# A four-net GNN kernel: the side work of its plain stage on resident indices, and other orders in SyncE, VectorE and ScalarE

**Profiler page.** The page is one execution under the profiler, slowest core; times in us unless marked ns, Lnnn a source line. Parts: engine busy times, 40 slices in busy tenths (PEclk is TensorE's granted clock), DMA queues, the critical chain, the costliest instruction groups (busy, mean ns, idle before and its releaser), DMA issues. The chain is left out here.

```text
span 6874.6 us, 127291 instructions
## 1 busy us (share of the span) xinstructions
PE 4515.9 (66%) x28875; PEld 3780.7 (55%) x28950; DVE 3833.9 (56%) x13851; ACT 2953.7 (43%) x7261; POOL 3552.3 (52%) x4582
## 2 busy tenths in 40 slices
PE   4888888888878767887789986660281282183065
PEld 2666666666656666666778876660271172072064
DVE  5666666766654487335777777770360261162176
ACT  3666666666633233334567765550130031031043
POOL 3434343444457174714655757106556556656666
PEclk9899999999999966998899998875695596596566
DMA  2555444445444275535743334322232132132133
GB/s 81 158 162 160 164 166 165 163 171 173 163 127 116 80 202 166 141 103 157 216 122 101 114 99 134 93 81 55 55 105 62 49 104 69 44 104 76 46 109 91
DMA packets 1002697, 815.63 MB, mean 119 GB/s; under 512 B 103820, under 2 KB 836818, under 8 KB 1002616
## 3 DMA queue, kind: packets, MB, share of 16 engines
q1 hardware_dynamic: 908536, 650.27, 30.8%
q0 software_dynamic: 94080, 164.48, 9.3%
HBM read 359.28 MB, written 459.01 MB: 119 GB/s over the span
## 5 line engine op out<-in xcount | busy, mean ns | idle before, releaser
L864 POOL DMA_INDIRECT G<-table,idx_all x1568 | 1525.4, 973 | 1284.9 <-issue 669.2
L1435 PE MATMUL PS<-G,S 128*128 (+2 forms) x4312 | 857.6, 306 | 5.8 <-DMA G<-table,idx_all 1.7
L1435 PEld LDWEIGHTS PS<-G,S 128*128 128x128 f32 x4312 | 733.8, 221 | 56.5 <-issue 48.1
L864 POOL DMA_INDIRECT G<-table,idx_l x588 | 583.2, 992 | 338.7 <-issue 178.3
L1758 ACT ACTIVATE CR<-PS 65x128 f32<-65x128 f32 (+3 forms) x1078 | 289.2, 268 | 1017.2 <-PE PS L1435 1005.6
L1435 PE MATMUL PS<-CR,LO 97*128 97x128 f32 (+1 forms) x4312 | 658.7, 302 | 64.6 <-ACT CR L1758 64.6
L1432 PE MATMUL PS<-ident,ES 128*98 128x128 f32 x16 | 4.2, 421 | 1003.5 <-DVE ES L475 1003.5
L1435 PE MATMUL PS<-G,FS 128*65 (+2 forms) x3234 | 514.2, 299 | 215.0 <-DVE den L1367 100.6
L1435 PEld LDWEIGHTS PS<-CR,LO 97*128 97x128 f32 x4312 | 610.8, 218 | 77.3 <-ACT CR L1758 77.3
L475 DVE COPY ES<-G 128x392 f32<-128x392 f32 x4 | 2.1, 527 | 1018.0 <-DMA G<-table,idx_all 1018.0
L1432 PEld LDWEIGHTS PS<-ident,ES 128*98 128x98 f32 x16 | 2.6, 191 | 1004.7 <-issue 1004.6
(11 more groups left out here) (292 smaller groups left out, 11284.0 us busy)
## 6 DMA issues: line engine op xcount, KB each, us to landing
table<-G SPq DMA_DIRECT2D x392, 260.0 KB, 2.7
table<-G SPq DMA_DIRECT2D x392, 256.0 KB, 2.6
table<-RO SPq DMA_DIRECT2D x245, 256.0 KB
table<-RO SPq DMA_DIRECT2D x196, 260.0 KB
OWN<-table SPq DMA_DIRECT2D x196, 260.0 KB
XIN<-xrows SPq DMA_DIRECT2D x196, 256.0 KB
OWN<-table SPq DMA_DIRECT2D x147, 256.0 KB
xrows<-RB SPq DMA_DIRECT2D x147, 256.0 KB
```

The source lines that it names most:

```text
L864: g.indirect_dma_start(G[:, t, 0:w], None, TAB[s], bass.IndirectOffsetOnAxis(ap=idx[:, t:t + 1], axis=0)).then_inc(gat[t % 4].sem, 16)
L1435: return nc.tensor.matmul(o, l, r, start=start, stop=stop)
```

**Starting point.**

| what | before |
|---|---|
| median of 3 runs | 6893.03 us (6882.67 to 6896.57) |
| the profiled execution's own time | 6876.37 us |
| its span | 6874.6 us |
| PE busy | 4515.9 us (66%) |
| PE weight loads busy | 3780.7 us (55%) |
| DVE busy | 3833.9 us (56%) |
| ACT busy | 2953.7 us (43%) |
| POOL busy | 3552.3 us (52%) |
| DMA | 815.63 MB, mean 119 GB/s |

**Task.**

```python
edge_index = jnp.stack([src, dst])
h = jnp.maximum(_layernorm(x, axis=-1), 0.0)
x = x + gcn(h, edge_index, W1, b1, W2, b2)            # 128 -> 256 -> 128, self-loops
h = jnp.maximum(_layernorm(x, axis=-1), 0.0)
x = x + sage(h, edge_index, w1l, b1l, w1r, w2l, b2l, w2r)
h = jnp.maximum(_layernorm(x, axis=-1), 0.0)
x = x + edge_net(h, edge_attr_16, lin_w, edge_w1, ...)  # three layers with edge attributes
h = jnp.maximum(_layernorm(x, axis=-1), 0.0)
x = x + gat(h, edge_index, W_in, a_src_in, ...)         # four attention layers, two heads
return x
```

**Change tried.** GpSimd no longer copies indices and node values into slots: its transfers read `idx_dst`, `idx_src`, `idx_x`, `node_val` and `node_src` where they lie, its loop is written out over 49 turns, and the waits that guarded the slots are gone. SyncE's list for a block has another order, and the attributes of a turn are loaded in that turn. VectorE and ScalarE norm the gathered rows one block later in part, and ScalarE copies the turned attributes at another place.

```diff
 # SyncE
             def next_attributes(q):
-                if q is None or not q[2]:
+                if q is None or q[2]:
                     return
...
-                alone(sp, (e_split.sem, e_split.at(0, m, "rest1")))
-                load_attributes(m + 1)
+                alone(sp, (e_split.sem, e_split.last(0, m, "rest1")))
+                load_attributes(m)
             def plain(m, b):
                 q0, q1, q2, q3 = (earlier((m, 0, b), k) for k in range(4))
+                next_attributes(q0)
+                load_x(q0)
+                keep(q3, "t8", q_v[3], "r8", PR[8])
+                keep(q1, "t1", q_a[1], "g", PG[1])
+                keep(q2, "t3", q_a[2], "g", PG[2])
+                keep(q3, "t9", q_v[3], "r9", PR[9])
                 keep_x_norm(q3)
-                load_x(q0)
+                keep(q2, "t4", q_a[2], "rA", PR[4])
+                keep(q3, "t10", q_v[3], "r10", PR[10])
+                keep(q1, "t2", q_a[1], "t1", PR[2])
+                keep(q3, "t11", q_v[3], "r11", PR[11])
                 keep(q3, "out", q_v[3], "xf", PY)
-                keep(q3, "t3", q_a[2], "g", PG[2])
-                keep(q3, "t8", q_v[3], "r8", PR[8])
+                keep_attributes(q2)
                 keep_x(q0)
-                keep(q1, "t1", q_a[1], "g", PG[1])
-                keep(q3, "t11", q_v[3], "r11", PR[11])
-                keep(q2, "t4", q_a[2], "rA", PR[4])
-                next_attributes(q1)
-                keep(q3, "t9", q_v[3], "r9", PR[9])
-                keep(q1, "t2", q_a[1], "t1", PR[2])
-                keep(q3, "t10", q_v[3], "r10", PR[10])
-                keep_attributes(q2)
 # GpSimd (node_gather alike)
             def node_scatter(n):
                 for j in range(4):
-                    if not isinstance(n, int) or n:
-                        pool.wait_ge(n_sc[j], n * 16)
-                g.tensor_copy(idx_slot[:, 0:4], idx_dst[:, ds(n * 4, 4)]).then_inc(n_idx, 1)
-                g.tensor_copy(node_slot[:, :, :], node_val[:, ds(n * 4, 4), :]).then_inc(n_val, 1)
-                alone(pool, (n_idx, n + 1), (n_val, n + 1))
...
+                    t = 4 * n + j
+                    g.indirect_dma_start(NODE, bass.IndirectOffsetOnAxis(ap=idx_dst[:, t:t + 1], axis=0),
+                                         node_val[:, t, :], None, bounds_check=N - 1,
+                                         oob_is_err=False).then_inc(n_sc[j], 16)
+            def x_rows(m):
+                if m:
+                    pool.wait_ge(st_x.sem, st_x.at(0, m))
+                    pool.wait_ge(ad.sem, ad.at(0, m))
                 for j in range(4):
+                    t = 4 * m + j
                     g.indirect_dma_start(M[:, j, :], None, x,
-                                         bass.IndirectOffsetOnAxis(ap=idx_slot[:, 4 + j:5 + j], axis=0)
+                                         bass.IndirectOffsetOnAxis(ap=idx_x[:, t:t + 1], axis=0)
                                          ).then_inc(gat[j].sem, 16)
+            SCATTERED = (QUADS + 1) // 2
+            for m in range(QUADS):
+                x_rows(m)
+                cut_attributes(m)
+                if m == SCATTERED:
+                    for j in range(4):
+                        pool.wait_ge(n_sc[j], 16 * QUADS)
+                k = m if m < SCATTERED else m - SCATTERED
+                for n in ((2 * k, 2 * k + 1) if m < LAST else range(2 * k, QUADS)):
+                    if n < QUADS:
+                        (node_scatter if m < SCATTERED else node_gather)(n)
 # VectorE
                 out_bias(q3)
-                x_inverse(q1)
-                x_shift(q1)
+                x_stats(q1)
                 stats(q0, 1)
                 with_bias(q1)
+                x_aggr(q1)
                 aggregate(q0, 1)
...
                 aggregate(q1, 2)
-                x_stats(q0)
+                x_inverse(q1)
                 inverse(q1, 2)
+                x_shift(q1)
                 shift(q1, 2)
                 shift(q0, 1)
                 rows(q2, 8)
-                x_aggr(q0)
                 rows(q2, 9)
...
-            dve.wait_ge(n_cp, QUADS)
+            for j in range(4):
+                dve.wait_ge(n_g[j], 16 * QUADS)
 # ScalarE
                 sampled(q2)
-                attributes(q2)
                 turned(q1, 1)
                 layer(q3, 10)
-                x_norm(q1)
+                x_norm(q2)
                 hidden(q1)
                 root(q0, 1)
                 root(q2, 3)
                 rows_a(q2)
+                x_root(q1)
                 norm(q2, 3)
                 turned(q2, 3)
                 convolved(q1)
                 root(q1, 2)
                 layer(q2, 8)
                 norm(q1, 2)
+                attributes(q1)
                 layer(q2, 9)
-                x_root(q0)
                 turned(q1, 2)
                 norm(q0, 1)
```

More of the change, by code:

```diff
@@ L175, in gnn_program @@
         idx_slot = sb("idx_slot", [P, 8], i32)
-        node_slot = sb("node_slot", [P, 4, 2])
         S = sb("S", [P, 8, P])
@@ L293, in gnn_program @@
         e_st = sem("e_st")
-        n_idx = sem("n_idx")
-        n_val = sem("n_val")
         n_sc = [sem(f"n_sc{j}") for j in range(4)]
         n_g = [sem(f"n_g{j}") for j in range(4)]
-        n_cp = sem("n_cp")
         AGG = ("C1", "C2", "S1", "S2", "LA", "LB", "GA", "GZ")
@@ L305, in steps @@
             return Steps(sem(name), order, by, start)
-        idxed = steps("idxed", {"X": ("slots",)})
         gat = [steps(f"gat{j}", {k: ("rows",) for k in KINDS}, 16) for j in range(4)]
@@ L636, in next_attributes @@
             def next_attributes(q):
-                if q is None or not q[2]:
+                if q is None or q[2]:
                     return
                 m = turn_of(q)
-                if isinstance(m, int) and m == LAST:
+                if isinstance(m, int) and m == 0:
                     return
-                alone(sp, (e_split.sem, e_split.at(0, m, "rest1")))
-                load_attributes(m + 1)
+                alone(sp, (e_split.sem, e_split.last(0, m, "rest1")))
+                load_attributes(m)
             def plain(m, b):
                 q0, q1, q2, q3 = (earlier((m, 0, b), k) for k in range(4))
+                next_attributes(q0)
[4 more added lines that the diff above has]
+                keep(q3, "t9", q_v[3], "r9", PR[9])
                 keep_x_norm(q3)
-                load_x(q0)
+                keep(q2, "t4", q_a[2], "rA", PR[4])
+                keep(q3, "t10", q_v[3], "r10", PR[10])
+                keep(q1, "t2", q_a[1], "t1", PR[2])
+                keep(q3, "t11", q_v[3], "r11", PR[11])
                 keep(q3, "out", q_v[3], "xf", PY)
-                keep(q3, "t3", q_a[2], "g", PG[2])
-                keep(q3, "t8", q_v[3], "r8", PR[8])
+                keep_attributes(q2)
                 keep_x(q0)
-                keep(q1, "t1", q_a[1], "g", PG[1])
-                keep(q3, "t11", q_v[3], "r11", PR[11])
-                keep(q2, "t4", q_a[2], "rA", PR[4])
-                next_attributes(q1)
-                keep(q3, "t9", q_v[3], "r9", PR[9])
-                keep(q1, "t2", q_a[1], "t1", PR[2])
-                keep(q3, "t10", q_v[3], "r10", PR[10])
-                keep_attributes(q2)
             load_attributes(0)
@@ L776, in node_scatter @@
                 for j in range(4):
-                    if not isinstance(n, int) or n:
-                        pool.wait_ge(n_sc[j], n * 16)
-                g.tensor_copy(idx_slot[:, 0:4], idx_dst[:, ds(n * 4, 4)]).then_inc(n_idx, 1)
-                g.tensor_copy(node_slot[:, :, :], node_val[:, ds(n * 4, 4), :]).then_inc(n_val, 1)
-                alone(pool, (n_idx, n + 1), (n_val, n + 1))
-                for j in range(4):
-                    g.indirect_dma_start(NODE, bass.IndirectOffsetOnAxis(ap=idx_slot[:, j:j + 1], axis=0),
-                                         node_slot[:, j, :], None, bounds_check=N - 1,
+                    t = 4 * n + j
@@ L785, in node_scatter @@
+                    g.indirect_dma_start(NODE, bass.IndirectOffsetOnAxis(ap=idx_dst[:, t:t + 1], axis=0),
+                                         node_val[:, t, :], None, bounds_check=N - 1,
                                          oob_is_err=False).then_inc(n_sc[j], 16)
             def node_gather(n):
-                g.tensor_copy(idx_slot[:, 0:4], idx_src[:, ds(n * 4, 4)]).then_inc(n_idx, 1)
-                alone(pool, (n_idx, n + (QUADS + 1)))
                 for j in range(4):
-                    g.indirect_dma_start(node_slot[:, j, :], None, NODE,
-                                         bass.IndirectOffsetOnAxis(ap=idx_slot[:, j:j + 1], axis=0)).then_inc(n_g[j], 16)
@@ L810, in beside_plain @@
+                    g.indirect_dma_start(node_src[:, t, :], None, NODE,
+                                         bass.IndirectOffsetOnAxis(ap=idx_src[:, t:t + 1], axis=0)).then_inc(n_g[j], 16)
+            def x_rows(m):
+                if m:
```

(20 more changed lines are left out.)

**Outcome.** Run time went down by 3.0%.

| what | before | after |
|---|---|---|
| median | 6894.8 us (4 runs) | 6685.11 us (4 runs, 6680.87 to 6687.94) |
| ratio, 95% interval | | 0.9698 (0.9681 to 0.9715) |
| span of the profiled execution | 6874.6 us | 6681.9 us |
| PE busy | 4515.9 us | 4418.0 us |
| DVE busy | 3833.9 us | 3833.9 us |

The kernel is 209.7 us faster, 2.14 us for each of the 98 blocks (209.7 / 98). The time comes out of the plain stage: VectorE's first instruction behind it starts at 1745.92 us instead of 1959.69 us, 213.8 us earlier. The spans of the two profiled executions differ by only 192.7 us, as the later stages took 4914.9 us in the one before and 4936.0 us in the one after.

A forecast was written before the change was run, and what follows sets the result against it. SyncE-caused VectorE waits hold the plain stage, then TensorE's rB product: 1.65 us slack less up to 0.65 us for ScalarE's copy leaves 1.0 to 1.65 us; 1.3 us over 98 blocks gives 127 us, so 6765 us (6690 to 6865).

The forecast's parts named there:

- SyncE's order is what VectorE waits for: Plain stage: SyncE stands at the store of out while older rows and the next x load queue behind it.
- Both of VectorE's waits, 3.3 us a block, are there to be won: Plain stage, 42 blocks: 74.8 us for table stores, 63.2 us for x rows; most should go, up to 3.3 us a block.
- The next bound is TensorE's rB product: Plain stage: VectorE's chain up to the hidden half needs this product, so not all of the saved waits shorten the block.
- The slack between the product's end and its use: rB product's end to VectorE's use: 2.2 and 1.1 us in two blocks, 1.65 us on average, of an 18.8 us block.
- ScalarE's copy of the attributes costs up to 0.65 us a block: Copy of turned attributes, 1.31 us every second block, moves ahead of a layer TensorE waits for: up to 0.65 us a block.
- GpSimd's shorter chain saves nothing: Middle of the plain stage: the others do not wait for GpSimd's chain, so shortening it saves nothing.
- The strongest way to the other side: Late gathers hold SyncE's store ahead of the x load: some 2.5 us a turn, 49 times, near 7010 us; slower: 0.07.

**Why the direction was right and the size was not.**

The main cause of the 209.7 us: in the kernel before, the store of out stood third in SyncE's list. SyncE waited there 11.1 us a block (478.3 us in 43 waits between 500 and 1300 us) until out was summed, then issued eleven transfers (nine in the other block of a turn) that had become ready meanwhile, and only then the next block's x load, 7.33 us after out. VectorE cannot start the next block's statistics without that load, and out is summed behind those statistics in VectorE's list: a closed round of 7.33 us to the load, 3.38 us to the statistics and 8.23 us to the next out, 18.94 us in all, the length of a block. With the store of out alone moved near the end of the list (behind that of t10) in the kernel before, the time was 6696.45 us (ratio 0.9704), as with the whole change (0.9698). With out alone put back in the changed kernel it was 6903.95 us (1.0005).

- **SyncE's order is what VectorE waits for.** Right, and shown both ways by that one line. What counted was the place of one store, and not that the whole list follows the order in which the rows become ready.
- **Both of VectorE's waits, 3.3 us a block, are there to be won.** The waits did shrink (63.2 to 22.4 us for x rows; that for table stores left the list), but they were not two prices. With out put back in the changed kernel, the store wait stayed away, VectorE waited 88.2 us for x rows and 67.2 us for TensorE's products (63.2 and 27.0 us before), and nothing was won. Only the x load closes the round.
- **The next bound is TensorE's rB product** (with w2r; VectorE's steps up to the hidden half need it). The traces agree in the main. The x load came 1.33 or 2.12 us behind out instead of 7.33, but the block became only 2.14 us shorter, and VectorE then took the rB product 0.09 us after its end in both blocks shown, 0.13 us on average over the 48 blocks between 500 and 1300 us. In 24 of them it stood idle just ahead of that use, 10.6 us in all. It also still waited 22.4 us for x loads, in 27 blocks, so the load is nearly as tight. That rB alone sets the new length of a block was not tried.
- **The slack between the product's end and its use: 2.2 and 1.1 us, 1.65 us on average.** This is the term that was mis-sized; at full clock it measured 2.2 us. The two blocks were no odd pair, as the mean over 42 blocks of the kernel before is 1.5 us. The 1.1 us were read in a block in which TensorE, after standing idle for 2.72 us, took 3.31 us for its sixteen w2 products instead of 2.02 us. That idle time was itself part of the wait that the change removes. With three products added so that TensorE stood idle there for at most 0.4 us, the kernel before showed 2.18 and 2.22 us of slack in the two blocks, and 2.1 us on average over 42. The gain was 2.14 us a block, close to the slack at full clock.
- **ScalarE's copy of the attributes costs up to 0.65 us a block.** Too high: TensorE waits 13.0 us for the rows concerned in the 48 blocks between 500 and 1300 us, 0.27 us a block. That is a wait and not yet a price: with the store of out alone moved, and the copy at its old place, this wait is absent and the kernel was no faster (6696.45 against 6685.11 us).
- With 2.2 us of slack, and nothing to 0.27 us off for the copy, the sum would have been 1.93 to 2.2 us a block, or 189 to 216 us for 98 blocks; I had taken 1.3 us and 127 us, and the end of the range (6690 us) missed 6685.11 us by 5 us.
- **GpSimd's shorter chain saves nothing.** Right: its part alone in the kernel before gave 6910.56 us, 0.15% slower (interval 0.06 to 0.25%).
- **The strongest way to the other side: late gathers hold the store of their rows, and with it the x load behind that store.** It did not happen: in the changed kernel SyncE waited for a gather there once in 800 us, for 0.2 us. With SyncE's old list put back in the changed kernel, whose norm of the gathered rows comes later, it does: 28.3 us of such waits, and 6986.13 us, 1.1% slower than before.

The moved norm of the edge rows seems to belong to the new list. With SyncE's new list alone in the kernel before, the time was 6796.58 us, half of the gain; there ScalarE waited 54.3 us in 800 us for the store of the last normed rows.

**What to carry to other kernels.**

On an engine that works through one list in order, look for the step that waits longest and ask what stands behind it: a store that is ready last belongs last, and the next load in front of whatever waits. Find the closed round (here out, x load, statistics, out) and see that no other wait lies inside it; a wait outside it is no price, however long it is. And when slack is to be the limit of a gain, read it where the idle time that goes away has not also slowed the engine it is measured on.

**What the runs showed of the hardware.**

TensorE's clock fell behind long waits, but not behind each of them. In the kernel before, the sixteen w2 products behind an idle time of 2.72 us took 3.31 us, and behind one of 1.68 us only 2.02 us; yet they also took 2.02 us behind one of 2.94 us:

```profile
735.12 2.02 PE L1435 MATMUL PS<-w,H1T 128*128 128x128 f32 x16 [2.94 <-DVE H1T L1099]
...
1001.14 2.02 PE L1435 MATMUL PS<-w,H1T 128*128 128x128 f32 x16 [1.68 <-DVE H1T L1099]
...
1020.16 3.31 PE L1435 MATMUL PS<-w,H1T 128*128 128x128 f32 x16 [2.72 <-DVE H1T L1099]
```

Of the 26 idle times of over 2.1 us ahead of these products between 500 and 1300 us, seven were followed by 2.02 us, so the length of the last wait alone does not settle it. Single products among them last 553 ns at most against a median of 275 ns, twice as long: the lower of the two levels, 1.2 instead of 2.4 GHz. The Trainium skill ("TensorE: Matmul & The Clock Gate", Part 1) names these two states, idle and busy, and says that a gate chooses between them by how busy TensorE has been recently. The trace agrees in that the slow products stand behind idle times, and does not show why seven long ones were followed by fast products. With the idle time filled, or shortened to 0.84 us by the change, the granted clock between 500 and 1300 us was 1.00 instead of 0.96. Filled alone it brought no time (6899.01 against 6900.96 us), since another round held the block.
